# Feed-forward tail in two pairs of tiles, and another sharing of the gate banks

### Which function is being tuned?

```python
def _layer(x, ...):                       # twice (DEPTH = 2), HID = 341
    x = x + local_attention(...) @ wo
    h = shift_token(x)
    h = (h - mu) / jnp.sqrt(var + 1e-05) * lg + lb
    h = h @ w1 + b1
    a, g = jnp.split(h, 2, axis=-1)
    return x + (a * gelu(g)) @ w2 + b2

x = x + _layernorm(attention(_layernorm(x)))
x = x + _layernorm(ffn_layers(_layernorm(x)))   # the last layernorm and add are in the last feed-forward layer
```

### What was edited?

The gate halves of chunks 1 and 2 go to bank 3 and that of chunk 0 keeps bank 2 for itself; the waits for a free bank follow. In the last step of the last layer, the projection, the sum, the moments, the inverse deviation, the normalization, the final add and the store are made for two tiles at a time. The second pair's projection goes to the other bank of the two (6 and 7), the final add of this step is VectorE's, and semaphores `E` order it.

```diff
+        G_BANK = (2, 3, 3)
...
+        def last_step(l, i):
+            return l == L - 1 and isinstance(i, int) and i == M - 1
+
+        def halves(l, i):
+            p = par_of(i, False)
+            return [(h, p, slice(TPB * h, TPB * h + TPB), bank[6 + (p ^ h)][:, TPB * h * P:(TPB * h + TPB) * P])
+                    for h in range(2)]
...
         def f_store(sp, l, i, odd=False):
+            if last_step(l, i):
+                for h, p, tt, _ in halves(l, i):
+                    sp.wait_ge(E["o"], h + 1)
+                    sp.dma_start(out[bass.ds(2 * i + h, 1)].rearrange("b (t p) d -> p (b t) d", p=P), f_o[:, p, tt, :]
+                                 ).then_inc(G[f"out{p}"], 16)
+                return
...
         def f_pool_end(pool, l, i, odd=False):
-            if l == L - 1:
+            if last_step(l, i):
+                until(pool, G["ln"], i)
+                for h, p, tt, _ in halves(l, i):
+                    inv_std(pool, f_ve2[:, tt], f_rs2[:, tt], f_mv2[:, tt, 1], E["mv"], h + 1, E["ve"], E["rs"])
+            elif l == L - 1:
...
-                nc.scalar.activation(f_g[0:w, c, :], bank[2 + c % 2][0:w, :], ACT.Gelu,
+                nc.scalar.activation(f_g[0:w, c, :], bank[G_BANK[c]][0:w, :], ACT.Gelu,
...
         def f_dve_out(dve, l, i, odd=False):
             dve.wait_ge(G["yb"], m + 1)
+            if last_step(l, i):
+                until(dve, G[f"out{p}"], 32 * (M // 2 * l) + 32 * (half_count(i) - 1))
+                dve.wait_ge(G["rs2"], i)
+                dve.wait_ge(G["ln"], i)
+                for h, p, tt, b in halves(l, i):
+                    dve.wait_ge(E["w"], h + 1)
+                    nc.vector.tensor_tensor(f_yn[:, p, tt].rearrange("p t d -> p (t d)"),
+                                            f_yb[:, p, tt].rearrange("p t d -> p (t d)"), b, ALU.add
+                                            ).then_inc(E["yn"], 1)
+                    dve.wait_ge(E["yn"], h + 1)
+                    stats(dve, f_yn[:, p, tt], f_st2[:, tt], f_mv2[:, tt], TPB, E["st"], TPB * (h + 1), E["mv"])
+                return
...
         def f_dve_last(dve, l, i, odd=False):
-            if l == L - 1:
+            if last_step(l, i):
+                dve.wait_ge(G[f"x1_in{par_of(i, odd)}"], 32 * half_count(i))
+                until(dve, G["o"], i)
+                for h, p, tt, _ in halves(l, i):
+                    dve.wait_ge(E["rs"], h + 1)
+                    for t in range(TPB):
+                        j = normal(f_ln[:, tt], f_yn[:, p, tt], f_mv2[:, tt], f_rs2[:, tt], t)
+                    j.then_inc(E["ln"], 1)
+                    dve.wait_ge(E["ln"], h + 1)
+                    nc.vector.tensor_tensor(f_o[:, p, tt], f_ln[:, tt], f_x1[:, p, tt], ALU.add).then_inc(E["o"], 1)
+            elif l == L - 1:
...
-                until(pe, G["g"], k - 1 if c else k)
-                nc.tensor.matmul(bank[2 + c % 2][0:w, :], w1_s[:, l, HID + c * P:HID + c * P + w], f_hT[:, p, :],
+                until(pe, G["g"], k - HC + 1 + c)
+                nc.tensor.matmul(bank[G_BANK[c]][0:w, :], w1_s[:, l, HID + c * P:HID + c * P + w], f_hT[:, p, :],
...
         def f_pe_down(pe, l, i, odd=False):
+            if last_step(l, i):
+                for h, p, tt, b in halves(l, i):
+                    if h:
+                        pe.wait_ge(G["yn"], m)
+                    for t in range(TPB):
+                        for c in range(HC):
+                            k = TPB * h + t
+                            j = nc.tensor.matmul(b[:, t * P:(t + 1) * P], f_u[0:HW[c], p, c, k * P:(k + 1) * P],
+                                                 w2_s[0:HW[c], l, c, :], start=(c == 0), stop=(c == HC - 1))
+                    j.then_inc(E["w"], 1)
+                return
```

More of the change, by code:

```diff
@@ L406, in build @@
             "st2", "mv2", "ve2", "rs2", "ln", "o", "out0", "out1")}
+        E = {k: sem("E_" + k) for k in ("w", "yn", "st", "mv", "ve", "rs", "ln", "o")}
         def until(eng, s, v):
```

### What does the profiler show before the change?

How to read it: one execution, slowest core, us unless ns; L and a number is a source line. 1 busy time by engine, 2 the same in 40 slices (tenths; PEclk the granted TensorE clock), 3 DMA queues, 4 the chain that set the end, 5 groups by cost and what they waited for, 6 DMA issues and landing times.

```text
span 1603.5 us, 52599 instructions
## 1 busy us (share of the span) xinstructions
PE 1555.3 (97%) x17093; PEld 1081.0 (67%) x17093; DVE 1403.9 (88%) x3248; ACT 1207.7 (75%) x3814; POOL 939.2 (59%) x1017
## 2 busy tenths in 40 slices
PE   8999999799999999999999989999999999999997
PEld 5676676477777777777656556777777777775664
DVE  5899999899999999999777769999999999987996
ACT  6888888499999999999822239999999999993221
POOL 3798988565555555555532225555555555564654
PEclk9999999999999999999999999999999999999999
DMA  4222211211111111111233311111111111123443
GB/s 128 72 64 65 65 56 54 56 46 44 39 46 39 46 41 40 46 39 46 55 85 96 92 44 43 39 48 37 46 42 40 46 39 46 37 66 83 119 120 84
DMA packets 201096, 93.77 MB, mean 58 GB/s; under 512 B 82578, under 2 KB 192060, under 8 KB 201020
## 3 DMA queue, kind: packets, MB, share of 16 engines
q1 hardware_dynamic: 200476, 92.54, 21.9%
q10 hardware_dynamic: 544, 0.26, 0.1%
HBM read 50.74 MB, written 25.23 MB: 47 GB/s over the span
## 4 chain that ended last, share of the span: by engine, by line
PE 88%; POOL 3%; issue 3%; DVE 3%; ACT 1%; DMA 0%; SPq 0%; POOLq 0%; DVEq 0%; ACTq 0%
PE banks L1079 15%; PE banks L1091 7%; PE banks L1184 7%; PE banks L1150 7%; PE banks L1173 6%; PE banks L1416 5%; PE banks L1431 5%; PE banks L1421 5%; PE banks L1206 4%; PE banks L1199 4%; PE banks L1141 3%; PE banks L1133 3%; PE banks L1122 3%; PE banks L648 2%; PE banks L606 2%
## 5 line engine op out<-in xcount | busy, mean ns | idle before, releaser
L857 POOL TENSOR_TENSOR pr<-pr,rl 128x512 f32<-128x512 f32 x256 | 310.4, 1213 | 275.0 <-DVE rl L985 274.9
L938 ACT ACTIVATE pr<-banks,nb 128x128 f32<-128x128 f32 x1024 | 363.1, 379 | 2.6 <-DVE nb L1001 2.6
L839 POOL TENSOR_TENSOR qrot<-qrot,rr 128x512 f32<-128x512 f32 x128 | 133.3, 1042 | 156.2 <-ACT rr L955 156.2
L938 ACT ACTIVATION_READ_ACCUMULATOR pr<-banks,nb 128x1 f32 x1024 | 224.1, 219 | 0.0
L1332 ACT ACTIVATE f_g<-banks,b_s 128x512 f32<-128x512 f32 (+1 forms) x96 | 65.8, 686 | 200.9 <-PE banks L1416 190.7
L1184 PEld LDWEIGHTS banks<-wo_s,oT 128*128 128x128 f32 x1024 | 134.7, 193 | 59.0 <-issue 57.4
L1001 DVE TENSOR_REDUCE nb<-banks 128x8 f32<-128x1024 f32 x128 | 156.7, 1224 | 7.0 <-PE banks L1133 6.7
L993 DVE TENSOR_REDUCE ss<-sq 128x16 f32<-128x1024 f32 x128 | 155.2, 1212 | 2.1 <-ACT sq L888 1.6
L773 DVE TENSOR_TENSOR m1q<-banks,ltab 128x512 f32<-128x512 f32 x128 | 88.5, 692 | 73.8 <-PE banks L1150 73.8
L1079 PE MATMUL banks<-ident,pr 128*128 128x128 f32 x1024 | 140.6, 280 | 4.6 <-POOL pr L857 4.6
L1184 PE MATMUL banks<-wo_s,oT 128*128 128x128 f32 x1024 | 136.0, 276 | 1.4 <-ACT oT L909 1.4
(11 more groups left out here) (128 smaller groups left out, 4134.0 us busy)
## 6 DMA issues: line engine op xcount, KB each, us to landing
ve<-vt SPq DMA_DIRECT2D x128, 128.0 KB, 2.2
hs<-y_d SPq DMA_DIRECT2D x128, 64.0 KB, 1.9
yt<-y_d SPq DMA_DIRECT2D x64, 128.0 KB, 2.1
y_d<-yn SPq DMA_DIRECT2D x64, 128.0 KB, 2.0
f_h<-y_d SPq DMA_DIRECT2D x128, 64.0 KB, 1.9
f_y<-y_d SPq DMA_DIRECT2D x64, 128.0 KB, 2.2
xa<-in_L_attn_x SPq DMA_DIRECT2D x32, 128.0 KB, 2.1
xr<-in_L_attn_x SPq DMA_DIRECT2D x32, 128.0 KB, 2.3
```

The source lines that it names most:

```text
L857: nc.gpsimd.tensor_tensor(pr[:, e], pr[:, e], rl[:, e].unsqueeze(2).broadcast_to([P, UH, P]), ALU.mult).then_inc(T[("ne", "no")[e]], 1)
L938: a = nc.scalar.activation(pr[:, e, j, :], bank[e][:, j * P:(j + 1) * P], ACT.Exp, bias=nb[:, X.t, UH * e + j:UH * e + j + 1], accum_out=l ...
```

### How fast was the old version?

| what | value |
|---|---|
| median of the runs | 1604.76 us |
| profiled execution, its own time | 1605.31 us |
| span of the profiled execution | 1603.5 us |
| granted TensorE clock, mean (share of full) | 0.994 |
| TensorE matmul busy | 1555.3 us, 97% |
| VectorE busy | 1403.9 us, 88% |
| ScalarE busy | 1207.7 us, 75% |
| GpSimd busy | 939.2 us, 59% |
| TensorE's share of the chain that ended last | 88% |
| feed-forward stretch, first layer (first gate pair to the loop's last steps) | from 808.6 us on |
| feed-forward stretch, second layer | from 1456.2 us to the end |
| two successive steps of the second layer, by the start of chunk 2 | 1512.00, 1520.45, 1528.98 us |
| two stores of one step, issue on SyncE | 0.90 us |

### What happened to the run time?

Faster: a run takes 0.52% less time than it did.

The changed kernel took 1595.81 us (median of six runs, 1594.56 to 1596.78), the kernel before 1604.66 us (median of six, 1602.85 to 1604.8): 8.85 us less, ratio 0.9948 with a 95% interval of 0.9935 to 0.9961. The profiled execution took 1596.78 us, with a span of 1595.0 us against 1603.5.

A forecast was written before the change was run, and what follows sets the result against it. The prediction took TensorE to bound both feed-forward stretches, about 8.49 us a step. Its terms: 1604.76 - 3.4 (first layer) - 1.9 (second layer) - 2.8 (the end) = 1596.7 us, range 1594.0 to 1600.2.

The forecast's parts named there:

- The first gate and its bank, in the first layer: First layer's feed-forward steps: with its own bank the first gate's weight load hides, 15 steps at 0.23 us, 3.4 us less.
- The room for the new wait: Feed-forward steps: the third gate's new wait on the second chunk's Gelu has over 2 us of room.
- The second layer: Its feed-forward steps: VectorE's work holds them at about 8.40 us; 12 at 0.09, three at 0.24, with slack 1.9 us less.
- The end: Last step in halves: second half's add 2.3 us earlier, at 1598.0, and only one store left; 2.8 us less in all.
- a way to a slower kernel: Power as costly for two columns, halves queuing, first gate's wait back at the second: 1606 us; chance of slower 0.02.

### Why the prediction came out right in its time, and where one term was wrong

The main cause of the 8.85 us is one wait, and it is shown. Before, chunks 0 and 2 shared a gate bank, so the first gate matmul of a step could not load its weights until the Gelu of the step before's third chunk had ended. The load then no longer hid under the matmuls ahead of it, and the gate's pair of matmuls took 0.18 to 0.26 us longer than the others, in 14 steps of each layer. The stretches give 3.20 us in the first layer and 3.21 us in the second, 6.41 of the 9.26 us that the changed stretches lose; the tail gives the other 2.85 us. With the banks of the change alone the kernel took 6.74 us less than before. With the new banks kept and only this wait put back, it took 1600.55 us, against 1600.65 us with the old banks and the last step in pairs, so the bank is worth nothing without the wait that it spares.

The first gate and its bank, in the first layer: forecast 3.4 us, 15 steps at 0.23. The trace gives 3.20 us. The mechanism and its size in a step were right, and the count was one too many: the first of the 15 long pairs waits for the scaled input and stayed at 1.13 us. The room for the new wait, that of the third gate on the second chunk's Gelu, was there: behind that first one, no pair of gate matmuls in the changed kernel's steps is longer than the 0.86 to 0.87 us of the others.

The second layer: this is the step that failed, a term that was mis-sized. The prediction took VectorE's own work as about 8.40 us a step and let it hold the step there, for 1.9 us in all. The steps became 8.27 us, TensorE's own length, and the stretch lost 3.21 us. With 0.26 us of work more for VectorE in each step the steps became 8.475 us, so its round is at most 8.215 us. VectorE was no limit, though by only about 0.05 us.

The difference of 0.18 us between 8.40 and 8.215 has two parts. One is the sum: the prediction saw a wait of 0.17 us in the step that it read, and the mean step of 8.49 us less 0.17 is 8.32, not 8.40; with 8.32 the term would have come to 12 x 0.17 + 3 x 0.24 = 2.8 us. The other came from reading the idle column as all the waiting there is. These two lines are of the kernel before's timeline of VectorE, second layer:

```profile
1511.67 0.38 DVE L435 BATCH_NORM_AGGREGATE f_mv<-f_st 128x2 f32<-128x6 f32 x4 [0.16 <-DVE f_st L431]
1512.21 0.81 DVE L1358 TENSOR_SCALAR f_hT<-banks,lngb 128x512 f32<-128x512 f32 x1 [0.16 <-PE banks L1404]
```

And these are the same two of the changed kernel, where the transposes came in time:

```profile
1541.42 0.38 DVE L437 BATCH_NORM_AGGREGATE f_mv<-f_st 128x2 f32<-128x6 f32 x4 [0.16 <-DVE f_st L433]
1541.71 0.79 DVE L1380 TENSOR_SCALAR f_hT<-banks,lngb 128x512 f32<-128x512 f32 x1
```

From start to start that is 0.54 us against 0.29, a wait of 0.25 us where 0.16 is shown. Over the twelve middle steps of the kernel before it was 0.48 to 0.60 us, with 0.16 to 0.23 us of idle shown in five of them and none in seven. The last 0.09 us of the row of 0.38 us overlaps the next instruction when that is free to start (1541.80 against 1541.71), so waiting hides under it. In eight of thirteen steps a further 0.04 to 0.05 us lay in front of the last normalization, with no idle time shown at all: it started 0.81 to 0.82 us behind the product before it, against 0.76 to 0.77 us in the other five. In the step that the prediction read, it started 0.04 us after GpSimd's power had ended (1525.29):

```profile
1524.25 1.04 POOL L426 TENSOR_TENSOR f_rs<-f_ve,half_neg 128x4 f32<-128x4 f32 x1
1524.51 0.74 DVE L1369 SCALAR_TENSOR_TENSOR f_u<-banks,b_s,f_g 85x512 f32<-85x512 f32 x1
...
1525.33 1.12 DVE L448 TENSOR_SCALAR f_ln<-f_yn,f_mv,f_rs 128x128 f32<-128x128 f32 x4
```

The end: forecast 2.8 us, measured 2.85 us by the traces and 2.97 us (0.9982, 0.9973 to 0.9991) with the old banks and the last step in pairs. That the two agree is luck, as two sizes inside it missed and cancelled. The last add came 1.97 us earlier after the projection's start, not 2.3; what follows it took 2.30 us, not 3.18, a saving of 0.88 us where about 0.5 was forecast for one store less to issue. Of the 0.88, 0.52 us is the issue (it ended 0.39 us behind the add, not 0.91), and 0.36 us lies between the issue's end and the span's (1.91 us, not 2.27); what made this second part shorter is not shown. Overlap with the second half's matmuls brought little: the last moments came only 0.37 us earlier, because VectorE was still busy with the normalization of the step before. With 0.26 us more on VectorE there, the tail grew by 0.21 us. The larger part, 1.60 us, came behind the moments, where power, normalization and add of two tiles stand in place of four and the add is VectorE's: 0.43 us against GpSimd's 1.26.

The prediction named a way to a slower kernel: a power that costs GpSimd as much for two columns as for four, halves that queue behind each other, and the wait coming back at the second gate. None of it came. The power took 0.71 us for two columns against 1.02 for four, that of the first half ended at 1590.26 us, before the second half's moments were ready (1590.28), and the second gate's pairs stayed at 0.86 us.

The time, 1596.7 us forecast and 1595.81 measured, lies within the range of 1594.0 to 1600.2, with one term wrong: the second layer's was 1.3 us too small. By the stretches the change was worth 9.26 us against 8.1 forecast, and the range, 6.2 us wide, was wide enough to take that.

TensorE's matmul rows were 97% busy before and after, although it gave back 6.4 us in the steps. The Trainium skill, Perfetto Trace Analysis, Identifying the Most-Contended Engine, calls matmul busy share no good measure of the distance to the limit, and this case agrees: the wait showed only as a pair of 1.12 us among pairs of 0.86. The Trainium skill, Perfetto Trace Analysis, Optimization Strategy, says that the same gap repeating on the engine that should be saturated can mean too little PSUM for the next tile. Here the gap repeated in 14 steps of each layer, and the cure was no more PSUM but which two of the three chunks share a bank.

### What carries over to other kernels?

When several tiles share a buffer, let those share it whose user and next writer are far apart in the issue order: here the gates of chunks 1 and 2 have the projection between them, over 2 us, while those of chunk 2 and the next chunk 0 had one pair of matmuls. Look at the way round the loop as well: chunk 2 and the next step's chunk 1 now share the bank too, with three pairs between their gates, and in the step shown of the changed kernel the load for chunk 1 began at 858.74 us, 1.18 us behind the Gelu's end (857.56).

Look for such a wait as one longer row among equal ones in the chain, and then at the releaser of the weight load in front of it. That name needs a check, as here, in the second layer of the kernel before:

```profile
1581.81 0.30 PEld L1416 LDWEIGHTS banks<-f_hT,w_s 128*128 128x128 f32 x2 [0.84 <-DVE f_hT L1358]
```

VectorE's scaling had ended 0.84 us earlier (1580.97). The third chunk's Gelu ended at 1581.69, 0.12 us before the load, and with the new banks this step's pair, too, fell from 1.10 to 0.86 us.

To judge whether another engine will be the next limit, take its start-to-start times in steps where it waits for nothing, or add a small known piece of work and see how much of it shows: its idle column leaves out waits that hide under the end of the instruction before.

### What did the runs show of the hardware that was not expected?

In six traces of kernels whose code up to there does the same work, the first gate pair of the first feed-forward began between 806.72 and 809.47 us: 2.75 us of scatter before the changed code runs at all. The attention between the two feed-forward stretches took 514.33 to 515.85 us in the same six. The feed-forward stretches and the tail repeat within about 0.04 us where nothing was changed. With differences of 3 us, stretches cut at the same instructions say more than the medians of a few runs.

VectorE and TensorE stood 0.05 us from equal in the second layer. With 0.26 us more work for VectorE, TensorE did not wait for the scaled input of the first gate, as was expected, but in front of the projection, which needs the third chunk's product.
